# First-phase attention scores as eight fp32 products on 32x64 parts of TensorE

**Trace summary.** How to read it: one execution, slowest core, us unless ns; L and a number is a source line. 1 busy time by engine, 2 the same in 40 slices (tenths; PEclk the granted TensorE clock), 3 DMA queues, 4 the chain that set the end, 5 groups by cost and what they waited for, 6 DMA issues and landing times.

```text
span 2883.8 us, 68093 instructions
## 1 busy us (share of the span) xinstructions
PE 2766.8 (96%) x25872; PEld 2362.1 (82%) x25872; DVE 2067.5 (72%) x3857; ACT 1545.6 (54%) x2677; POOL 1161.1 (40%) x1626
## 2 busy tenths in 40 slices
...
DMA packets 84397, 155.69 MB, mean 54 GB/s; under 512 B 8256, under 2 KB 41024, under 8 KB 79680
## 3 DMA queue, kind: packets, MB, share of 16 engines
...
## 4 chain that ended last, share of the span: by engine, by line
PE 60%; POOL 23%; issue 10%; DVE 4%; ACT 2%; POOLq 1%; DMA 0%; DVEq 0%; ACTq 0%
PE WORK L513 8%; PE WORK L514 8%; PE WORK L515 8%; PE EB L662 7%; PE EB L637 5%; POOL PR L480 4%; PE WORK L626 4%; POOL ZB L488 4%; POOL XR L476 3%; POOL RSTD L461 3%; POOL ZB L489 3%; PE SBANK L617 2%; PE SBANK L618 2%; PE SBANK L513 2%; PE WORK L662 2%
## 5 line engine op out<-in xcount | busy, mean ns | idle before, releaser
L480 POOL TENSOR_TENSOR PR<-PR,SM 128x1024 f32<-128x1024 f32 x128 | 243.4, 1905 | 1437.5 <-DVE SM L1118 1436.4
L513 PE MATMUL SBANK<-XH,WQH 128*128 128x256 f32 x1024 | 294.4, 287 | 0.0
L513 PE MATMUL WORK<-WSH,XH 128*128 128x256 f32 x1024 | 292.4, 286 | 0.1
L515 PE MATMUL SBANK<-XH,WQL 128*128 128x256 f32 x1024 | 289.6, 283 | 0.0
L515 PE MATMUL WORK<-WSH,XL 128*128 128x256 f32 x1024 | 289.6, 283 | 0.0
L514 PE MATMUL WORK<-WSL,XH 128*128 128x256 f32 x1024 | 289.5, 283 | 0.0
L514 PE MATMUL SBANK<-XL,WQH 128*128 128x256 f32 x1024 | 289.4, 283 | 0.0
L875 ACT CAST ETB<-WORK 128x512 fp32r<-128x512 f32 x256 | 148.7, 588 | 243.5 <-PE WORK L626 171.2
L797 ACT ACTIVATE KT<-WORK,BIAS 64x512 fp32r<-64x512 f32 x256 | 174.9, 683 | 183.0 <-PE WORK L515 179.6
L990 DVE SCALAR_TENSOR_TENSOR KT<-WORK,BIAS,KT 64x512 fp32r<-64x512 f32 x256 | 192.0, 750 | 106.4 <-ACT KT L797 102.7
L1076 DVE TENSOR_TENSOR ETB<-WORK,ETB 128x512 fp32r<-128x512 f32 x256 | 174.4, 689 | 107.8 <-ACT ETB L875 106.2
...
## 6 DMA issues: line engine op xcount, KB each, us to landing
...
XR<-_attn_hidden_states_dram SPq DMA_DIRECT2D x128, 256.0 KB, 2.7
out_dram<-ZB SPq DMA_DIRECT2D x128, 256.0 KB, 2.1
...
```

The lines of the kernel that those rows point to most:

```text
L480: nc.gpsimd.tensor_tensor(pr, pr, SM[:, s, :].rearrange("p (h a) -> p h a", a=1).to_broadcast([P, HEADS, LM]), ALU.mult).then_inc(b_norm, 1)
L513: nc.tensor.matmul(out_ap, lh, rh, start=start, stop=False)
L515: return nc.tensor.matmul(out_ap, ll, rh, start=False, stop=stop)
```

**Starting point.**

| | before |
|---|---|
| median of 3 runs (lowest, highest) | 2886.28 us (2884.66, 2887.98) |
| the profiled execution, its time and its span | 2885.72 us, 2883.8 us |
| granted TensorE clock, mean | 0.984 of full |
| TensorE matmul busy | 2766.8 us, 96% |
| VectorE busy | 2067.5 us, 72% |
| ScalarE busy | 1545.6 us, 54% |
| GpSimd busy | 1161.1 us, 40% |
| longest wait of TensorE in sum (L747, for ScalarE's L925) | 58.2 us |

**Computes.**

```python
qkv = hidden_states @ Wqkv + bqkv            # (8, 2048, 1536)
q, k, v = heads of qkv                       # 16 heads of 32
q = q * scale                                # 1 / sqrt(32)
q_l = q.reshape(b, h, 64, 32, dh).mean(axis=3)
k_l = k.reshape(b, h, 64, 32, dh).mean(axis=3)
sim1 = einsum('bhid,bhjd->bhij', q, k_l)
sim2 = einsum('bhid,bhjd->bhij', q_l, k_l)
sim3 = einsum('bhid,bhjd->bhij', q_l, k)     # 64 x 2048 a head
attn1, attn2, attn3 = softmax of each over its last axis
attn2_inv = pinv(attn2)                      # 6 iterations
out = attn1 @ (attn2_inv @ (attn3 @ v))
x = layernorm(x + (out @ Wout + bout))
x = layernorm(x + int8_linear(x, rhs))
```

**Patch.** The keys are kept once, in fp32, in place of a high and a low fp32r half: ScalarE writes those of the even pair of a group and VectorE those of the odd pair, each from its half of the bank, one 64x512 operation each. KT holds two groups, and the steps of group 1 join those of group 0 at the end of the sequence before (for the first sequence, ahead of the loop). The landmark queries are kept in fp32 and twice, in both halves of the partitions. A pair's scores are one step of eight fp32 products, each with 32 rows, 64 columns of weights and 512 tokens: four on the row parts and then four more, for the second column half. So rows 0 to 63 and 64 to 127 of SBANK hold different tokens, and banks hold the two heads in turn. The maxima and the sums of the halves are joined by small operations of VectorE. ET and AV take the tokens in the order that follows. The tables of steps of all engines are new.

```diff
 def ahead(step):
 
-    return step[0] == "XT" or step[:2] == ("K", 0)
+    return step[0] == "XT" or step[0] == "K" and step[1] < 2
...
+V0.0 V0.1 LM V0.2 LMT V0.3 SIM S0 V0.4 V0.5 PINV0 V0.6 V0.7 PINV1 ET0.0 S1 ET0.1 K2.0 K2.1 AV0.0 ET0.2 AV0.1 ET0.3
+PINV2 K2.2 ET1.0 PINV3 AV0.2 AV0.3 S2 PINV4 ET1.1 K2.3 PINV5 ET1.2 AV1.0 AV1.1 ET1.3 PINV6 YT0 AV1.2 AV1.3 ET2.0
+PINV7 S3 ET2.1 K3.0 K3.1 K3.2 ET2.2 AV2.0 AV2.1 ET2.3 PINV8 YT1 AV2.2 AV2.3 PINV9 ET3.0 S4 ET3.1 PINV10 ET3.2 AV3.0
...
-        QLH, QLL = (sb(n, [P, G, 256], F32R) for n in ("QLH", "QLL"))
+        QD = sb("QD", [P, G, 2, LM])
+        Q = sb("Q", [P, G, 256])
...
-            KT = sb("KT", [P, 2, N], F32R, phase1)
+            KT = sb("KT", [P, 2, 2, N // 2], F32, phase1)
...
-            NM3 = sb("NM3", [P, PAIRS], F32, phase1)
+            NM3 = sb("NM3", [P, PAIRS, 2], F32, phase1)
+            M2, M2S, R2, R2S = (sb(n, [P, 2], F32, phase1) for n in ("M2", "M2S", "R2", "R2S"))
...
-                        pe.wait_ge(k_lo, b * (G * CH) + at[0] * CH + at[1] + 1)
+                        pe.wait_ge(k_act, b * (G * CH) + at[0] * CH + at[1] + 1)
+                        pe.wait_ge(k_dve, b * (G * CH) + at[0] * CH + at[1] + 1)
...
                     elif kind == "S":
-                        _, p, c = st
-                        g = p // 2
-                        pe.wait_ge(k_lo, b * (G * CH) + g * CH + c + 1)
+
+
+                        p = st[1]
+                        g, q = p // 2, p % 2
+                        pe.wait_ge(k_act, b * (G * CH) + g * CH + CH)
+                        pe.wait_ge(k_dve, b * (G * CH) + g * CH + CH)
                         if p:
-                            pe.wait_ge(s_exp, b * (PAIRS * CH) + (p - 1) * CH + c + 1)
-                        elif c == 0:
-                            pe.wait_ge(lm_hi, b * 8 + 8)
-                            pe.wait_ge(lm_lo, b * 4 + 4)
-                        cols, toks = slice((p % 2) * P, (p % 2) * P + P), slice(c * 512, (c + 1) * 512)
-                        nc.tensor.matmul(SBANK[:, toks], QLH[:, g, cols], KT[:, p % 2, toks], start=True, stop=False)
-                        nc.tensor.matmul(SBANK[:, toks], QLL[:, g, cols], KT[:, p % 2, toks], start=False, stop=True
-                                         ).then_inc(s_ready, 1)
+                            pe.wait_ge(s_exp, b * (PAIRS * CH) + p * CH)
+                        else:
+                            pe.wait_ge(qd_act, b + 1)
+                            pe.wait_ge(qd_dve, b + 1)
+                        for x in range(2):
+                            for i in range(4):
+                                r = slice(32 * i, 32 * i + 32)
+                                mm = nc.tensor.matmul(SBANK[64 * x:64 * x + 64, i * 512:(i + 1) * 512], QD[r, g, q, :],
+                                                      KT[r, g % 2, q, x * 512:(x + 1) * 512], start=True, stop=True)
+                        mm.then_inc(s_ready, 1)
                     elif kind == "ET":
                         _, p, c = st
                         w = bank_free(b, st, last)
-                        pe.wait_ge(s_exp, b * (PAIRS * CH) + p * CH + c + 1)
-                        for k in range(4):
-                            at = c * 512 + k * P
-                            mm = nc.tensor.transpose(w[:, k * P:(k + 1) * P], E3[:, at:at + P], IDENT[:])
+                        pe.wait_ge(s_exp, b * (PAIRS * CH) + p * CH + 2 * (c // 2) + 2)
+                        for h in range(2):
+                            for k in range(2):
+                                at, to = (2 * (c // 2) + h) * 512 + (2 * (c % 2) + k) * P, (2 * h + k) * P
+                                mm = nc.tensor.transpose(w[:, to:to + P], E3[:, at:at + P], IDENT[:])
                         mm.then_inc(et_ready, 1)
                     elif kind == "AV":
                         _, p, c = st
                         if c == 0 and p:
                             pe.wait_ge(yc_dve, b * PAIRS + p)
-                        pe.wait_ge(v_lo, b * TILES + (p // 4) * (TILES // 2) + 2 * c + 2)
+                        pe.wait_ge(v_lo, b * TILES + (p // 4) * (TILES // 2) + (3, 4, 7, 8)[c])
                         pe.wait_ge(et_lo, b * (PAIRS * CH) + p * CH + c + 1)
                         for k in range(4):
-                            t = 4 * c + k
-
-                            mm = nc.tensor.matmul(AVB[:, 0:2 * P], VHL[:, t, p % 4, :], ETB[:, c % 2, k, :], start=t == 0,
-                                                  stop=t == TILES - 1)
+                            t = (2 * (c // 2) + k % 2) * 4 + 2 * (c % 2) + k // 2
+                            mm = nc.tensor.matmul(AVB[:, 0:2 * P], VHL[:, t, p % 4, :], ETB[:, c % 2, k, :],
+                                                  start=c == 0 and k == 0, stop=c == CH - 1 and k == 3)
                         mm.then_inc(av_ready, 1)
...
-            def k_high(b, g, c, w):
+            def k_even(b, g, c, w):
                 act.wait_ge(k_ready, b * (G * CH) + g * CH + c + 1)
-                for q in range(2):
-                    r = slice(64 * q, 64 * q + 64)
-                    nc.scalar.activation(KT[r, q, c * 512:(c + 1) * 512], w[r, :], ACT.Identity,
-                                         bias=BIAS[r, G + g:G + g + 1]).then_inc(k_hi, 1)
+                r = slice(64 * (c // 2), 64 * (c // 2) + 64)
+                nc.scalar.activation(KT[r, g % 2, 0, (c % 2) * 512:(c % 2 + 1) * 512], w[0:64, :], ACT.Identity,
+                                     bias=BIAS[0:64, G + g:G + g + 1]).then_inc(k_act, 1)
 
...
-                        for i in range(4):
-                            r = slice(32 * i, 32 * i + 32)
-                            nc.scalar.copy(QLH[r, :, i * LM:(i + 1) * LM], LMS[r, 0:G, :]).then_inc(lm_hi, 1)
-                        for i in range(4):
-                            r, other = slice(32 * i, 32 * i + 32), slice((32 * i + 64) % P, (32 * i + 64) % P + 32)
-                            nc.scalar.copy(QLH[other, :, i * LM:(i + 1) * LM], LMS[r, 0:G, :]).then_inc(lm_hi, 1)
+                        nc.scalar.copy(QD[0:64, :, 0, :], LMS[0:64, 0:G, :])
+                        nc.scalar.copy(QD[64:P, :, 0, :], LMS[0:64, 0:G, :]).then_inc(qd_act, 1)
...
-                            act.wait_ge(et_ready, b * (PAIRS * CH) + (p - 1) * CH + c + 1)
+                            act.wait_ge(et_ready, b * (PAIRS * CH) + (p - 1) * CH + 2 * (c // 2) + 2)
                         nc.scalar.activation(E3[:, c * 512:(c + 1) * 512], SBANK[:, c * 512:(c + 1) * 512], ACT.Exp,
-                                             bias=NM3[:, p:p + 1], scale=SCALE,
+                                             bias=NM3[:, p, c % 2:c % 2 + 1], scale=SCALE,
                                              accum_out=R3[:, p, c:c + 1]).then_inc(s_exp, 1)
...
-                        nc.scalar.copy(ETB[:, c % 2, :, 0:P], w[:].rearrange("p (k m) -> p k m", k=4)
-                                       ).then_inc(et_hi, 1)
+                        nc.scalar.copy(ETB[:, c % 2, :, 0:P].rearrange("p k (h m) -> p h k m", h=2),
+                                       w[:].rearrange("p (h k m) -> p h k m", h=2, k=4)).then_inc(et_hi, 1)
...
-            def first_keys(c):
-                k_high(0, 0, c, WORK[WORK_BANK["K", 0, c]])
+            def first_keys(g, c):
+                k_even(0, g, c, WORK[WORK_BANK["K", g, c]])
...
-            def k_low(b, g, c, w):
-                toks = slice(c * 512, (c + 1) * 512)
-                for q in range(2):
-                    r, other = slice(64 * q, 64 * q + 64), slice(64 - 64 * q, 128 - 64 * q)
-                    dve.wait_ge(k_hi, b * (G * CH * 2) + (g * CH + c) * 2 + q + 1)
-                    ins = nc.vector.scalar_tensor_tensor(KT[other, q, toks], w[r, :], BIAS[r, G + g:G + g + 1],
-                                                         KT[r, q, toks].bitcast(F32), ALU.add, sub)
-                ins.then_inc(k_lo, 1)
+            def k_odd(b, g, c, w):
+                dve.wait_ge(k_ready, b * (G * CH) + g * CH + c + 1)
+                r = slice(64 * (c // 2), 64 * (c // 2) + 64)
+                nc.vector.tensor_scalar(KT[r, g % 2, 1, (c % 2) * 512:(c % 2 + 1) * 512], w[64:P, :],
+                                        BIAS[64:P, G + g:G + g + 1], None, ALU.add).then_inc(k_dve, 1)
...
-                        for i in range(4):
-                            r = slice(32 * i, 32 * i + 32)
-                            dve.wait_ge(lm_hi, b * 8 + i + 1)
-                            nc.vector.tensor_tensor(QLL[r, :, i * LM:(i + 1) * LM], LMS[r, 0:G, :],
-                                                    QLH[r, :, i * LM:(i + 1) * LM].bitcast(F32), sub).then_inc(lm_lo, 1)
+                        dve.wait_ge(lm_sum, b + 1)
+                        nc.vector.tensor_copy(QD[0:64, :, 1, :], LMS[64:P, 0:G, :])
+                        nc.vector.tensor_copy(QD[64:P, :, 1, :], LMS[64:P, 0:G, :]).then_inc(qd_dve, 1)
...
```

(91 more changed lines are left out.)

47 lines of the change are left out of this document (28 added, 19 removed).

**Effect.** Faster: a run takes 2.9% less time than it did.

The kernel after takes 2802.4 us (median of 4 runs, 2799.8 to 2804.7) against 2885.8 us: ratio 0.971, interval 0.9693 to 0.9727, 83 us faster. The profiled execution took 2799.8 us with a span of 2797.8 us; before it was 2885.7 and 2883.8.

The account below looks back on a forecast made before the run. The prediction took TensorE, busy 96% of the span, as the bound. Scores would save 0.8 us in each of 64 pairs, about 50 us, and all else nought: 2838 us, range 2798 to 2900, chance of faster 0.75.

Parts of the forecast that it names:

- A pair's eight products take about 1.1 us, since parts overlap: Score products on TensorE: eight fp32 products of 512 columns on eight parts overlap, 1.0 to 1.25 us a pair, taken as 1.1.
- the lossless end of the estimate: Score products: if each part keeps its own pace of 1.97 ns a column, eight give 0.25 ns, 1.0 us a pair.
- The old scores take 1.9 us a pair, so 0.8 us is saved, 50 us in all: Old scores on TensorE: eight fp32r products 0.24 us apart, 1.9 us a pair; 0.8 us less in each of 64 pairs.
- All of it on the path that sets the end: Score products on TensorE: the whole saving of about 50 us lies on the path that sets the kernel's end.
- All else, small gains against the gaps of the new order, counts as nought together: Rest of the kernel: little gains elsewhere against maxima waiting for all of a pair's scores and possible gaps, together nought.
- Half of the operations that keep the keys brings little by itself: Keeping keys on ScalarE and VectorE: half the operations, some 87 and 96 us, go; worth little, as both have room.
- There is little to be had from the waits of TensorE, 117 us of idle time in all: TensorE's waits over the whole kernel: 117 us of idle time in all, with not much to gain from them.

**Why the prediction was right, and where it fell short.**

The prediction was faster by 48 us (2838, range 2798 to 2900); the kernel became faster by 83 us (2885.8 to 2802.4). The direction and the mechanism it named held; more than a third of the gain was not in its sum. That the time lies in the range, 4 us from its low end, is in part luck: the move that brought the rest is not in the prediction.

The main cause is that the first phase of each sequence, where TensorE works almost without a break (busy for all of 176.3 us before and for 159.4 of 160.7 us after), lost 15.6 us. Two things took 19.3 us away, and 3.7 came back. The scores went from 17.0 to 8.4 us a sequence, by eight fp32 products on eight parts at once. And 10.7 us of key products of the second group left the phase for the end of the sequence before, where they cost little: the chain of work that ended last goes through GpSimd there in six sequences of seven, and with three quarters of these products left out the kernel took 2801.8 us, the same as with them (at a lower clock in the second phase, 0.97 in place of 1.00, which took part of what was left out).

Step by step:

- *A pair's eight products take about 1.1 us, since parts overlap.* Right: 1.04 us, and 1.06 us on the mean of all pairs. It was derived from products on two parts (0.99 ns a column) and four parts (0.61 ns); with eight it is 0.25 ns, the lossless end of the estimate.
- *The old scores take 1.9 us a pair, so 0.8 us is saved, 50 us in all.* The term was too small. It took a pair's eight products to run back to back, at their distance in the midst of a run, 0.24 us. But the old scores stood in pieces between other steps, 23 in a sequence. In 16 of these the first product took 0.31 to 0.34 us, as the first of the score products that it was read from did (0.33), and in 6 the last one took 0.33 us. In sum a pair took 17.0 / 8 = 2.12 us, so 1.06 us were saved, 68 us in all.
- *All of it on the path that sets the end.* Right in the new order: with the products run twice, TensorE had 55 us more to do and the kernel took 53 us longer. It is not so in any order: the same products and keys in the old order, with one group of keys ahead, took 2949.1 us, 64 us more than the kernel before. TensorE's scores were just as short there, but TensorE, which did not wait in that phase before, waited 10 us a sequence, the longest time behind a pair's four maxima, which came as one block of 2.5 us on VectorE; and its other steps took 6 us longer.
- *All else, small gains against the gaps of the new order, counts as nought together.* This is the step that failed: the move of the second group's keys out of the first phase, which is part of the change, was not priced at all. It takes 10.7 us out of eight first phases and adds 10.3 us once, ahead of the first sequence: 75 us. Against it stand 58 us: the eight second phases together grew by 25 us, and the first phases, from which scores and keys took 68 + 86 us, fell by 121 us only, so 33 us came back there (15 in waits, 12 in turning the exponentials). So 68 + 75 - 58 = 85 us, and the span fell by 86. With the second group put back into the first phase, and the order changed by hand to make room, the kernel took 2923.7 us, 121 us more; that is more than the 78 us that the products took there, and the rest belongs to that order.
- *Half of the operations that keep the keys brings little by itself.* Nothing contradicts it: ScalarE and VectorE are busy 113 and 51 us less, and neither sets the pace of the first phase, where TensorE is busy 99% of the time.
- *There is little to be had from the waits of TensorE, 117 us of idle time in all.* The sum stayed, 112.6 us, but it was the wrong thing to look at. What counts is how much of a stage TensorE is needed: all of the first phase, but not the end of the second, where GpSimd and its neighbours set the pace. Most of the work moved from the one to the other was saved.

Another reason looked as good from the traces: TensorE in the old kernel waited 3.7 and 2.7 us at the end of each of the first seven sequences and ran at half its clock for 3.4 to 6.8 us after each wait, and the new one mostly did not. Filling these waits in the old kernel with products that nobody reads brought 15.5 us (2869.9 us), so the clock did cost something there. But it is not what made the new kernel faster: its second phase, where these waits were, is 181.3 us against 179.1, and the first phase, which holds the gain, had the full clock in both kernels.

What stays open is the share of the new order by itself; the old products in the new order were not run. The 3.7 us that came back in the first phase are 1.5 us in the turns of the exponentials, 1.3 us of waits, and the rest spread over many steps. The turns now stand next to products of another kind more often: 15 steps of a sequence in place of 6 come right behind products on parts, where the first turn takes 0.165 us in place of 0.109, and in 15 in place of 9 the last turn takes 0.20 us up to the next product in place of 0.03.
